# A recommendation tower on TensorE: one layer bank for each tile, a new order of the layers, and waits between the gathers

## The edit

Gathers are counted from 0 over all tiles. Gather 39 now waits for gram 0, gather 41 for gram 1 and gather 52 for gram 2; the gathers of tile 2 are 28 to 41 and those of tile 3 are 42 to 55. The layers of a tile use one PSUM bank (banks alternate by tile), `h1` has two buffers and `h2` lies where `dist` was. The layers of tiles 0 and 1 run one after the other after gram 1, in one piece, and those of tile 2 after gram 2. ScalarE no longer takes half of the first layer's outputs; VectorE takes them all for the first three tiles, and ScalarE takes the second layer's. The last looked-up pair is moved to `vecs` in two parts, and gram 0 waits for the first only. The slots of the fields in `vecs` are ordered anew. At the head, the first broadcast ids go out on the SyncE queue and the row numbers alone on ScalarE's.

```diff
+DENSE_SLOT = 23
+SET_SLOT = [0, 2, 4, 6, 8, 10]
+GROUP_SLOT = [12, 16, 20, 24]
...
-    n = CHUNKS[u // 2 * 2:u // 2 * 2 + 2]
-    half = min(n) // 2
-    cs = range(half) if u % 2 == 0 else range(half, max(n))
-    return [(c, s) for c in cs for s in range(2) if c < n[s]]
-
-
-UNITS = 2 * PAIRS
+    n = [CHUNKS[j] for j in SETS[u // 2]]
+    half, rest = min(n) // 2, (min(n) + max(n)) // 2
+    cs = [*range(half), *range(min(n), rest)] if u % 2 == 0 else [*range(half, min(n)), *range(rest, max(n))]
+    return [(c, s) for c in cs for s in range(len(n)) if c < n[s]]
...
+PAUSES = (39, 41, 52)
...
-ACT_MARKS = [0, 1, 0, 1, 1, 0, 1, 1, 1, 1, 1, 1]
-ACT_AT = [2, 3, 3, 3, 3, 3, 3, 3, 3, 3, 4, 4]
+ACT_MARKS = [0, 1, 1, 1, 1, 0, 1, 1, 1, 1, 1, 1]
+ACT_AT = [3, 3, 3, 3, 3, 3, 3, 3, 3, 3, 4, 4]
...
-        h1 = sb("h1", [P, NT1, P])
-        h2 = sb("h2", [P, NT2, BATCH])
+        h1 = sb("h1", [P, 2, NT1, P])
+
+        h2 = dist[:].rearrange("p (m b) -> p m b", m=NT2)
...
+        h1_at = [[h1_ps[t % 2][:, n * P:(n + 1) * P] for n in range(NT1)] for t in range(TILES - 1)]
+        h2_at = [[h1_ps[t % 2][:, m * P:(m + 1) * P] for m in range(NT2)] for t in range(TILES - 1)]
+        h1_at.append([turn_ps[1 + n // 2][:, n % 2 * P:(n % 2 + 1) * P] for n in range(NT1)])
+        h2_at.append([turn_ps[1 + m][:, 0:P] for m in range(NT2)])
...
+            sp.dma_start(ids_bc[:, 0:len(SETS[0]), :], ids_oh[0:len(SETS[0])].rearrange("(o j) b -> o j b", o=1).to_broadcast(
+                [P, len(SETS[0]), BATCH])).then_inc(bc_in[0], 16)
...
+                    if t * len(GATHERED) + k in PAUSES:
+                        pool.wait_ge(gram_done, PAUSES.index(t * len(GATHERED) + k) + 1)
...
-            act.dma_start(ids_bc[:, 0, :], ids_oh[0:1, :].to_broadcast([P, 2 * BATCH])).then_inc(bc_in[0], 16)
...
-            def move_looked_up(k):
+            def move_looked_up(k, b0=0, b1=BATCH):
                 act.wait_ge(looked_up, 2 * k + 2)
-                nc.scalar.activation(vecs[:, :, 1 + 2 * k:3 + 2 * k], pair_banks[k % 2][:].rearrange("d s b -> d b s"),
+                at, n = SET_SLOT[k], len(SETS[k])
+                nc.scalar.activation(vecs[:, b0:b1, at:at + n], set_banks[k % 2][:, 0:n, b0:b1].rearrange("d s b -> d b s"),
                                      ACT.Copy).then_inc(fixed_ready, 1)
...
-            move_looked_up(5)
+            move_looked_up(5, 0, P)
+            move_looked_up(5, P, BATCH)
             move_group(1, 3)
             act.wait_ge(weights_in, 6 * 16)
             move_group(2, 0)
             near_pairs(0)
-            relu_h1a(0)
+            near_pairs(1)
             move_group(2, 1)
-            near_pairs(1)
             relu_h2(0)
             move_group(2, 2)
             move_group(2, 3)
-            relu_h1a(1)
+            relu_h2(1)
             move_group(3, 0)
             near_pairs(2)
             move_group(3, 1)
-            relu_h2(1)
             move_group(3, 2)
             move_group(3, 3)
-            relu_h1a(2)
...
-            def relu_h1b(t):
+            def relu_h1b(t, ns=range(NT1)):
                 dve.wait_ge(h1_done, 2 * t + 2)
-                if t > 0:
-                    dve.wait_ge(h2_done, NT2 * t)
-                for n in range(NT1 // 2, NT1):
-                    m = n - NT1 // 2
-                    nc.vector.tensor_scalar(h1[:, n, :], h1_at[t][1][:, m * P:(m + 1) * P], b1_sb[:, n:n + 1], 0.0,
-                                            ALU.add, ALU.max).then_inc(h1b_ready, 1)
+                for n in ns:
+                    nc.vector.tensor_scalar(h1[:, t % 2, n, :], h1_at[t][n], b1_sb[:, n:n + 1], 0.0, ALU.add, ALU.max
+                                            ).then_inc(h1b_ready, 1)
...
             pair_products(0)
             zt_copy(0)
+            pair_products(1)
             relu_h1b(0)
-            pair_products(1)
-            relu_h2_far(0)
             zt_copy(1)
             relu_h1b(1)
             pair_products(2)
-            relu_h2_far(1)
             zt_copy(2)
             relu_h1b(2)
...
+            def first_of_bank(t, n):
+                return n == 0 or (t == TILES - 1 and n == NT1 // 2)
...
+                one_bank = t < TILES - 1
                 for m in range(NT2):
                     for n in range(NT1):
                         if m == 0 and n == 0:
-                            pe.wait_ge(h1a_ready, NT1 // 2 * (t + 1))
-                        if m == 0 and n >= NT1 // 2:
-                            pe.wait_ge(h1b_ready, NT1 // 2 * t + n - NT1 // 2 + 1)
-                        last = nc.tensor.matmul(h2_at[t][m], w2_sb[:, n, m * P:(m + 1) * P],
-                                                h1[:, n, :], start=(n == 0), stop=(n == NT1 - 1))
+                            if one_bank:
+                                pe.wait_ge(h1b_ready, NT1 * (t + 1))
+                            else:
+                                pe.wait_ge(h1a_ready, NT1 // 2)
+                        if m == 0 and n >= NT1 // 2 and not one_bank:
+                            pe.wait_ge(h1b_ready, NT1 * t + n - NT1 // 2 + 1)
+                        last = nc.tensor.matmul(h2_at[t][m], w2_sb[:, n, m * P:(m + 1) * P], h1[:, t % 2, n, :],
+                                                start=(n == 0 and not (one_bank and m > 0)), stop=(n == NT1 - 1),
+                                                skip_group_check=True)
                     last.then_inc(h2_done, 1)
...
+            pe.wait_ge(fixed_ready, SET_COUNT)
             pe.wait_ge(dense_moved, 1)
             gram(0, 0, PARTS)
             pe.wait_ge(weights_in, 6 * 16)
             pe.wait_ge(w1_summed, 1)
             gram(0, 1, PARTS)
+            pe.wait_ge(fixed_ready, SET_COUNT + 1)
             layer1_dense(0, [0])
             gram(0, 2, PARTS)
             gram(0, 3, PARTS)
@@ -585,64 +609,59 @@
             layer1_dense(0, [3])
             gram(0, 7, PARTS)
             turn_group(2, 0)
+            layer1_dense(1, [0, 1])
             gram(1, 0, PARTS)
             gram(1, 1, PARTS)
-            turn_pairs(0)
+            layer1_dense(1, [2])
             gram(1, 2, PARTS)
             gram(1, 3, PARTS)
-            layer1_pairs(0, [0])
+            turn_pairs(0)
             gram(1, 4, PARTS)
-            layer1_pairs(0, [1])
             gram(1, 5, PARTS)
-            layer1_pairs(0, [2])
+            layer1_dense(1, [3])
             gram(1, 6, PARTS)
-            layer1_pairs(0, [3])
             gram(1, 7, PARTS)
+            layer1_pairs(0)
+            turn_pairs(1)
             turn_group(2, 1)
+            layer1_pairs(1)
             layer2(0)
             turn_group(2, 2)
-            turn_pairs(1)
             turn_group(2, 3)
+            layer2(1)
+            pe.wait_ge(h2_ready, NT2)
             gram(2, 0, PARTS)
             gram(2, 1, PARTS)
-            pe.wait_ge(h2_ready, 1)
-            pe.wait_ge(h2_far_ready, 1)
-            layer1_dense(1, [0])
+            layer1_dense(2, [0])
             gram(2, 2, PARTS)
-            layer1_dense(1, [1])
             gram(2, 3, PARTS)
-            layer1_dense(1, [2])
+            layer1_dense(2, [1])
             gram(2, 4, PARTS)
-            layer1_dense(1, [3])
             gram(2, 5, PARTS)
-            layer1_pairs(1, [0])
+            layer1_dense(2, [2])
             gram(2, 6, PARTS)
-            layer1_pairs(1, [1])
+            layer1_dense(2, [3])
             gram(2, 7, PARTS)
-            layer1_pairs(1, [2, 3])
             turn_group(3, 0)
-            layer2(1)
-            turn_group(3, 1)
-            turn_pairs(2)
-            pe.wait_ge(h2_ready, 2)
-            pe.wait_ge(h2_far_ready, 2)
-            layer1_dense(2)
-            turn_group(3, 2)
-            layer1_pairs(2)
-            turn_group(3, 3)
             layer3(0)
             layer3(1)
+            turn_pairs(2)
+            turn_group(3, 1)
+            layer1_pairs(2)
+            turn_group(3, 2)
+            turn_group(3, 3)
+            pe.wait_ge(vecs_moved, GROUPS * (TILES - 1) + 2)
+            layer1_dense(3, [0])
             gram(3, 0, PARTS)
             gram(3, 1, PARTS)
-            layer1_dense(3, [0])
+            layer1_dense(3, [1])
             gram(3, 2, PARTS)
             gram(3, 3, PARTS)
-            layer1_dense(3, [1])
+            layer1_dense(3, [2])
             gram(3, 4, PARTS)
             gram(3, 5, PARTS)
-            layer1_dense(3, [2])
+            layer1_dense(3, [3])
             gram(3, 6, PARTS)
-            layer1_dense(3, [3])
             gram(3, 7, PARTS)
             layer2(2)
```

More of the change, by code:

```diff
@@ L29 @@
 GATHERED = [f for f in range(FIELDS) if f not in ONEHOT]
-FIXED = 1 + NOH
 GROUP = [4, 4, 3, 3]
@@ L33 @@
 GROUP_AT = [sum(GROUP[:i]) for i in range(GROUPS + 1)]
+DENSE_SLOT = 23
+SET_SLOT = [0, 2, 4, 6, 8, 10]
+GROUP_SLOT = [12, 16, 20, 24]
 assert GROUP_AT[-1] == len(GATHERED) and SLOTS % 2 == 1
 RAWS = 3
-PAIRS = NOH // 2
+SETS = [[0, 1], [2, 3], [4, 5], [6, 7], [8, 9], [10, 11]]
```

(82 more changed lines are left out.)

## The program it belongs to

```python
# 512 examples, 26 id fields, tables of 1000, 1250, 12500 or 125000 rows of 128 floats
e = jnp.stack([tbl_0[ids[:, 0]], ..., tbl_25[ids[:, 25]]], axis=1)        # (512, 26, 128)
sd = jnp.einsum('bfd,bd->bf', e, dense)                                   # (512, 26)
ss = jnp.einsum('bfd,bgd->bfg', e, e)
pairs = ss[:, iu, ju]                                                     # upper triangle, 325
h = jnp.concatenate([dense, sd, pairs, dense], axis=1)                    # (512, 607)
h = jnp.maximum(h @ W_top1 + b_top1, 0.0)                                 # 512
h = jnp.maximum(h @ W_top2 + b_top2, 0.0)                                 # 256
y = h @ W_top3                                                            # (512, 1)
```

## Baseline

| what | value |
|---|---|
| time, median of 3 runs | 140.71 us (139.76 to 162.97) |
| the profiled execution's own time | 139.82 us |
| its span in the profile | 137.6 us |
| TensorE matmuls busy | 101.4 us (74%) |
| VectorE, ScalarE busy | 58.8 us, 57.4 us |
| GpSimd busy (the 56 gathers) | 60.6 us |
| DMA | 14.31 MB, mean 104 GB/s |

### Profiler output for the unedited kernel

How to read it: one execution, slowest core, us unless ns; L and a number is a source line. 1 busy time by engine, 2 the same in 40 slices (tenths; PEclk the granted TensorE clock), 3 DMA queues, 4 the chain that set the end, 5 groups by cost and what they waited for, 6 DMA issues and landing times.

```text
span 137.6 us, 3360 instructions
## 1 busy us (share of the span) xinstructions
PE 101.4 (74%) x1504; PEld 84.3 (61%) x1504; DVE 58.8 (43%) x86; ACT 57.4 (42%) x73; POOL 60.6 (44%) x60
## 2 busy tenths in 40 slices
PE   0089999999889999992220112969988998988991
PEld 0068888886668678861100111858876897977890
DVE  0099997959589699700000000051360054102520
ACT  3176299929999999514000000030260033210320
POOL 0477878788787878877787770000000000000000
PEclk9999999999999999999555555599999999999999
DMA  3986768555776996221222120000000000000000
GB/s 55 324 324 229 247 210 259 177 156 194 245 232 202 338 300 189 49 56 39 57 57 52 43 57 19 5 5 5 5 0 5 5 5 0 0 5 5 5 0 1
DMA packets 6112, 14.31 MB, mean 104 GB/s; under 512 B 2141, under 2 KB 2269, under 8 KB 6098
## 3 DMA queue, kind: packets, MB, share of 16 engines
q1 hardware_dynamic: 4018, 10.15, 22.8%
q0 software_dynamic: 1792, 3.67, 9.6%
q10 hardware_dynamic: 288, 0.27, 1.0%
HBM read 14.09 MB, written 0.00 MB: 102 GB/s over the span
## 4 chain that ended last, share of the span: by engine, by line
PE 43%; issue 26%; ACT 19%; DMA 4%; DVE 3%; another core or an unknown queue 2%; ACTq 0%
PE gram_ps L500 11%; PE h_ps L526 7%; ACT dist L269 5%; ACT hi L257 5%; ACT onehot L272 4%; PE gram_ps L473 4%; PE h_ps L518 4%; DMA rows_sb<-rows 4%; ACT vecs L282 3%; PE gram_ps L477 3%; PE h_ps L538 3%; PE turn_ps L488 2%; PE h_ps L477 2%; ACT vecs L277 2%
## 5 line engine op out<-in xcount | busy, mean ns | idle before, releaser
L236 POOL DMA_INDIRECT got<-tbl,ids_sb x56 | 60.4, 1078 | 21.5 <-issue 16.8
L384 DVE TENSOR_SCALAR onehot<-ids_bc,rows_sb 128x1024 fp32r<-128x1024 int16 (+1 forms) x43 | 29.5, 745 | 9.1 <-DMA rows_sb<-rows 6.5
L500 PE MATMUL gram_ps<-vecs 128*27 128x27 f32 x1024 | 16.3, 196 | 20.4 <-issue 16.9
L500 PEld LDWEIGHTS gram_ps<-vecs 128*27 128x27 f32 x1024 | 12.3, 110 | 24.2 <-issue 18.0
L282 ACT ACTIVATE vecs<-turn_ps 128x512 f32<-128x512 f32 (+1 forms) x16 | 9.9, 618 | 40.0 <-PE turn_ps L488 37.2
L473 PE MATMUL gram_ps<-onehot,hi 128*128 128x512 f32 x50 | 14.7, 440 | 7.9 <-DVE onehot L384 7.4
L399 DVE STREAM_TRANSPOSE zfull<-gram_ps 128x864 f32<-128x864 f32 x3 | 3.2, 1076 | 32.9 <-PE gram_ps L500 32.9
L386 DVE TENSOR_TENSOR lo<-raw,hi 128x1024 fp32r<-128x1024 f32 (+1 forms) x12 | 15.4, 1283 | 3.5 <-issue 1.9
L473 PEld LDWEIGHTS gram_ps<-onehot,hi 128*128 128x128 f32 x50 | 10.0, 210 | 10.3 <-DVE onehot L384 7.5
L473 PE MATMUL h_ps<-onehot,hi 128*128 128x512 f32 x52 | 13.8, 402 | 1.0 <-issue 1.0
L257 ACT ACTIVATE hi<-raw 128x1024 fp32r<-128x1024 f32 (+1 forms) x11 | 12.2, 1113 | 1.9 <-PE gram_ps L477 1.2
(11 more groups left out here) (48 smaller groups left out, 79.5 us busy)
## 6 DMA issues: line engine op xcount, KB each, us to landing
raw<-oh SPq DMA_DIRECT2D x8, 512.0 KB
raw<-oh SPq DMA_DIRECT2D x3, 640.0 KB
ids_bc<-ids_oh SPq DMA_DIRECT2D x5, 256.0 KB
got<-tbl,ids_sb POOLq DMA_INDIRECT x56
w1p_sb<-w_pairs SPq DMA_DIRECT2D x1, 702.0 KB
raw<-oh SPq DMA_DIRECT2D x2, 256.0 KB, 5.4
w1d_sb<-w_dense SPq DMA_DIRECT2D x1, 512.0 KB
w_sb<-w SPq DMA_DIRECT2D x1, 512.0 KB
```

Source lines behind the costliest of these rows:

```text
L236: nc.gpsimd.indirect_dma_start(out=got[:, t, k, :], out_offset=None, in_=tables[k], in_offset=bass.IndirectOffsetOnAxis(ap=ids_sb[:, at:at ...
L384: nc.vector.tensor_scalar(there, row_numbers, rows_sb[:, c:c + 1], None, ALU.is_equal).then_inc(oh_dve, 1)
L500: last = nc.tensor.matmul(gram_ps[BLK * j:BLK * j + SLOTS, b, 0:SLOTS], v, v, start=True, stop=True)
```

## Timing with the edit

The kernel now needs 9.9% less time.

The changed kernel takes 126.96 us (median of 10 runs, 125.53 to 152.3) against 140.61 us for the kernel before: a ratio of 0.9015, 95% interval 0.8968 to 0.9062. Ratios leave slower, disturbed executions out and the one profiled here is among those: it took 126.84 us at a mean granted clock of 0.932, where the fastest of the ten took 125.53 us at 0.958. Its span is 124.7 us (137.6 before).

A forecast was written before the change was run, and what follows sets the result against it. TensorE in gram 0 was taken as bound neither by matmuls nor data, but starved of instructions by gathers in flight. Gram 3 at 98.7 plus 3, about 101.5, plus 17 gives span 118.5; plus 2.2, about 121 us, range 116 to 130.

The forecast's parts named there:

- 22 us on its end: Gram 0 on TensorE: with gathers kept away it ends near 68.5 instead of 90.46, 22 us earlier.
- 16.9 us as the sum of these waits: Gram 0 on TensorE: idle waits for which no releaser shows, 16.9 us in all.
- the old stretch of 30.2 us: From the end of gram 0 to gram 3, 90.46 to 120.63: moved forward, it puts gram 3 at 98.7.
- a start near 62.5 us: Gram 0: starts near 62.5 us, with the shorter eviction ahead of it.
- 6 us of work: Gram 0: needs some 6 us at the speed seen from 85.87.
- forecast near 68.5: End of gram 0: near 68.5 us instead of 90.46.
- I add 3 us: Behind gram 0: gathers 41 to 51 may starve layers and gram 2, 52 to 55 come late; 3 us given back.
- 17 us were forecast: From gram 3 to the end: stays 137.6 less 120.6, 17 us.
- The way to a slower time: Gram 0: crawl has another cause, ends near 90; gram 3 at 124.5, time about 144 us; chance of slower 0.05.
- of instructions: TensorE in gram 0: gathers in flight starve it of instructions; the trace gives only the coincidence.

## Afterwards

### Why the prediction was right in direction and range, and 6 us short

**Main cause: gathers in flight were holding TensorE up.** With gathers in flight, TensorE got through 26 records between 63.9 and 85.9 us (24 of tiny matmuls and 2 of the first layer; then 63 in one microsecond), with waits of up to 2.5 us that no releaser explains: the crawl. The prediction took this for an effect of the gathers and put 22 us on its end; it gave 16.9 us as the sum of these waits, which is that of all grams, and 15.2 us of it belong to the crawl. Gram 0 ended 22.15 us sooner (68.31 against 90.46). The same changed kernel without the pauses takes 142.0 us, 1% more than before: all of the gain hangs on them. With the tile-3 gathers replaced by plain DMAs of the same size, one every 1.8 us, and no pauses, the crawl stopped 2.7 us after the last gather's issue, though the plain DMAs ran on for 20 us. So in this one run, which left out tile 3's ids, the indirect gathers did it and not bytes in flight.

**The pauses alone are not enough.** The kernel before with nothing but the pauses comes to a ratio of 0.9635, the rest of the change without them to 1.0102, both together to 0.9015: the gain is in their product. Held back, the gathers 41 to 51 must run beside something. In the old order that is gram 2, 256 records of tiny matmuls, and it crawls for 11 us. The new order puts the layers of tiles 0 and 1 there, some 90 records that mostly run 0.1 us each, and gram 2 runs after the last of these gathers. The prediction moved the old stretch of 30.2 us forward as it stood and gave the order no part in the result; that is not what happened: in the old order the pauses alone are worth 3.6%, not 10%.

**The start and the length of gram 0 missed, in opposite directions.** Forecast were a start near 62.5 us and 6 us of work. It started at 58.23 and took 10.1 us. Of the first miss, the ids on another queue may have given 2.6 us (put back, gram 0 starts at 60.85) and the shorter eviction 1.5; but the kernel before with only the pauses added also started it at 60.80 instead of 63.37, so this division is not firm. The second miss follows from the first: GpSimd was no sooner, gather 38 was issued at 59.96 as before (60.06), so gram 0 now started ahead of the last gathers and crawled until 62.16. From there it took 6.15 us. The clock is no part of this miss: from 62 to 68 us the granted clock was 0.52, all but the lower of its levels, 1.2 GHz, to which it had fallen in the crawl, but the speed that the forecast took was read at such a clock too:

```profile
84.00:90.00 6.00, 4.47 (x173) 3.53 (x176) 0.00 (x0) 0.00 (x0) 0.00 (x0) 0.56 0.01 3
```

(The kernel before, columns as below.) That the end, forecast near 68.5, came out right is in part luck: the forecast tied it to the start of gram 0 and took that start 4 us too late. The traces tie it to the gathers. In five kernels with pauses (the changed one, the old order, the old head, and the third pause moved or taken out) gram 0 started between 58.23 and 60.85 us and always ended 8.2 to 8.5 us after the issue of gather 38, the last ahead of the first pause. Nor is a sooner start worth anything without the pauses: there gram 0 started at 58.88 and ended at 90.56.

**The step that failed: "I add 3 us" for what is given back behind gram 0.** The forecast named the mechanism for TensorE and put 3 us on it; measured were 9.59 us, three times that. With the head put back the same stretch took 39.64 us, as in the changed kernel (39.69), so the size is not that of one execution. Against the run without pauses, where no gather is left behind gram 0, it divides so:

| part | how it is read | us |
|---|---|---|
| the new order itself, no gathers | 31.46 less 30.10 | 1.4 |
| layers beside gathers 41 to 51, up to gram 2 | 93.37 - 68.31, less 109.29 - 90.56 | 6.3 |
| gram 2 | 99.15 - 93.37, less 114.55 - 109.29 | 0.5 |
| from gram 2 to gram 3, with gathers 52 to 55 | 108.00 - 99.15, less 122.02 - 114.55 | 1.4 |

The 0.5 us and nearly all of the last 1.4 us are clock: at a granted clock of 0.50 the first 64 records of gram 2 took 0.96 us instead of 0.74, and tile 2's first layer 4.31 us instead of 2.94. The large part, 6.3 us, came from engines that the forecast had not thought of. TensorE went through the first layers beside the gathers at full pace (24 records in 2.94 us, as without gathers), but VectorE took up tile 1's result 4.8 us after it was there and ScalarE tile 0's second layer 6.7 us after, both about as the gathers ran out (the last of them was issued at 88.68, between the two). That the gathers hold these engines as they hold TensorE in the crawl is inferred from this timing and from the two runs told below the table of windows. TensorE stood idle from 85.8 to 89.4 us, its granted clock fell to 0.50, and the second layer of tile 1 took 3.78 us instead of 1.95. These windows of the changed kernel show the clock (us; busy time and instructions of PE, PEld, DVE, ACT, POOL; PEclk; DMA share; GB/s):

```profile
62.00:68.00 6.00, 5.84 (x214) 4.73 (x218) 0.00 (x0) 0.00 (x0) 0.00 (x0) 0.52 0.01 3
...
80.00:86.00 6.00, 5.39 (x46) 5.15 (x46) 0.39 (x1) 0.24 (x1) 4.65 (x5) 1.00 0.24 57
86.00:92.00 6.00, 2.60 (x12) 2.60 (x13) 1.13 (x4) 0.12 (x1) 2.84 (x3) 0.69 0.17 44
```

With gathers 42 to 55 all moved behind gram 2 both late starts were gone (VectorE at 83.60, ScalarE at 85.38) and gram 2 started at 87.72 instead of 93.37; with the third pause taken out, so that four gathers more ran in the row, they moved out by 6.0 and 5.3 us. So this loss too is the gathers', not the new order's.

**The end held.** From gram 3 to the end 17 us were forecast and 16.7 measured; span and time are 2.1 us apart. The sum is then 68.3 + 39.7 + 16.7 + 2.1 = 126.8 us, where the forecast had 68.5 + 33 + 17 + 2.2.

**The way to a slower time did not come.** It had gram 0 crawl to 90 us whatever the gathers did, say because of the fetch of TensorE's instructions itself, and the time near 144 us. With the gathers held the crawl ended 2.2 us after the issue of the last one in flight, at 62.16.

**A fetch of instructions does not explain the crawl.** The prediction said that gathers in flight starve TensorE "of instructions". That gathers in flight hold it up is shown; the last two words are not. The instruction queue moved 12 packets of together 0.20 MB before and after, with as many matmul records. By the Trainium skill (Runtime: NRT & Kernel Launch, Instruction fetch mechanics) each engine fetches its instructions by DMA in blocks of 16 KiB as it runs, and this is mostly hidden. The trace agrees on the blocks: each of the 12 packets has 16384 bytes. Their times in the trace of the kernel before speak against a fetch in the crawl: one ran from 56.0 to 57.4 us, and the next on either instruction queue began at 87.2. So nothing was fetched while TensorE crawled, and the 63 records that ran from 85.87 on were there without a new packet. The late starts look the same: with the third pause taken out, no packet moved between 86.7 and 101.3 us, and VectorE and ScalarE took up their work at 94.22 and 97.18.

**What stays open** is how a gather holds the engines up: GpSimd's making of descriptors, its queue, or scattered reads. No run took these apart. For the waits themselves the profile shows only that no semaphore released them.

### What to carry to other kernels

If an engine that works in many short instructions idles with no releaser while GpSimd issues indirect gathers, as here, treat the gathers' timetable as part of that engine's schedule: hold them while the tiny work runs, and place them beside long instructions. Test the hold and the new order each alone before crediting either, since here one gave 3.6%, the other cost 1%, and together they gave 10%. Then look at the engines that pick up the results: VectorE and ScalarE can be late as well; here a chain of short hand-overs between engines lost 6.3 us beside eleven gathers.

### What the runs showed of the hardware that was not expected

- Beside indirect gathers TensorE got through 26 records in 22 us; free of them it takes 5.8 us for the 264 records of gram 2 and the layer parts in it (93.37 to 99.15). Plain DMAs of 64 KB every 1.8 us did nothing of the kind, in one run.
- No instruction packet moved in these 22 us (none between 57.4 and 87.2 us), and 63 records ran from 85.87 on ahead of the next one.
- The gathers reach VectorE and ScalarE too: 4.8 and 6.7 us late beside 11 gathers, 11.2 and 12.4 us late beside 15 (matmuls done at 83.0 against a start at 94.22; at 84.8 against 97.18). Not every instruction is hit; in the same stretch VectorE took up tile 0's first layer on time.
- Tiny work that starts sooner beside the gathers gains nothing: without pauses gram 0 started 4.5 us sooner than before and ended 0.1 us later, and with them it ended 8.2 to 8.5 us after the issue of the last gather ahead of the first pause, wherever it started.
